# A quantised cross-attention and feed-forward kernel: activations transposed by DMA in place of TensorE

## The diff under test

The f16 tile is transposed by a DMA from SBUF to SBUF that ScalarE issues right after it has written the tile. In batch 0 a tile takes two such DMAs, one for each half of the contraction dimension, in batch 1 one; the order of the blocks of batch 0 in `XYh` changes with it. TensorE's transposes, their PSUM banks and ScalarE's copies are gone, and with them the semaphores `tp_ready` and `q1_ready`; TensorE waits for the landing of the DMAs instead. ScalarE's loop over the steps of batch 0 is written out, and TensorE's loop takes in the two steps that stood behind it.

```diff
@@ q1T
-            n, h = NT // 2 + k // 2, k % 2
+            n, h = NT // 2 + k % (NT // 2), k // (NT // 2)
@@ semaphores
+        q1_in = [sem("q1_in0"), sem("q1_in1")]
+        turned = [32, 16]
+        def q1_landed(t):
+            return turned[0] * min(t // 2 + 1, MT // 2) + turned[1] * max(t // 2 + 1 - MT // 2, 0)
@@ SyncE
-            wait(sp, tp_ready, 4 * MT)
+            sp.wait_ge(q1_in[1], q1_landed(2 * MT - 1))
             sp.dma_start(TT[0], cent_t.rearrange("p k c -> p (k c)")).then_inc(cent_in, 16)
@@ ScalarE
             def to_f16(t, s):
                 wait(act, u8_ready, t + 1)
-                wait(act, tp_ready, 2 * t - 2)
-                apart(act, t)
+                if t >= 2:
+                    act.wait_ge(q1_in[s], q1_landed(t - 2))
                 act.activation(xqs[s], xu[s], ACT.Identity, bias=col(NZI1)).then_inc(xq_ready, 1)
-            def place_q1T(b, t, m, s):
...
+            def turn(t, s):
+                b, m = t // MT, t % MT
+                act.wait_ge(xq_ready, t + 1)
+                if b == 0:
+                    for h in range(2):
+                        act.dma_start_transpose(
+                            XYh[:, NT // 2:NT, 2 * MB + h * MB + m * P:2 * MB + h * MB + (m + 1) * P],
+                            xqs[s][:, h * MB:(h + 1) * MB]).then_inc(q1_in[s], 16)
+                else:
+                    if m == 0:
+                        act.wait_ge(q1_in[1 - s], q1_landed(t - 1))
+                    act.dma_start_transpose(q1T1[:, :, m * P:(m + 1) * P], xqs[s]).then_inc(q1_in[s], 16)
@@ ScalarE, pairs of tiles of batch 0
                 to_f16(2 * j, 0)
+                turn(2 * j, 0)
                 to_f16(2 * j + 1, 1)
+                turn(2 * j + 1, 1)
                 if j == 0:
                     dequant_ctx(j, j, 0)
-                place_q1T(0, 2 * j, 2 * j, 0)
                 if j == PEEL - 2:
                     dequant_ctx(j + 1, j + 1, 0)
-                if j % 2 == 0:
-                    root(2 * j + 2, 0, 2)
-                    place_q1T(0, 2 * j + 1, 2 * j + 1, 1)
-                else:
-                    place_q1T(0, 2 * j + 1, 2 * j + 1, 1)
-                    root(2 * j + 2, 0, 2 if j < PEEL - 1 else 1)
+                root(2 * j + 2, 0, 2 if j < PEEL - 1 else 1)
@@ TensorE
-            def transposes(t, s):
...
+            def q1_tiles(t):
+                for s in range(2):
+                    pe.wait_ge(q1_in[s], q1_landed(t - 2 + s))
-            for t in range(PEEL):
-                transposes(t, t % 2)
             def batch0(frac):
+                q1_tiles(PEEL)
                 for n in range(PEEL):
-                    if n == 0:
-                        pe.wait_ge(q1_ready, 2 * PEEL)
                     pe.wait_ge(q2_ready, 2 * n + 2)
                     group(0, n, 0, n, n, frac)
-                    if n % 2 == 1:
-                        for s in range(2):
-                            transposes(PEEL + n - 1 + s, s)
-                pe.wait_ge(q1_ready, 2 * MT)
+                q1_tiles(MT)
...
             def batch1(frac):
-                pe.wait_ge(q1_ready, 4 * MT)
+                q1_tiles(2 * MT)
```

More of the change, by code:

```diff
@@ L160, in bass_xattn_ffn @@
         ps = [ctx.enter_context(nc.psum_tensor(f"ps{i}", [P, G], F32)) for i in range(8)]
-        ps_t = [[ps[4 + 2 * s + h][:, :].bitcast(F16).rearrange("p (k m) -> p k m", m=P) for h in range(2)] for s in range(2)]
         (x_in0, x_in1, c_in0, c_in1, par_in, xt_in0, xt_in1, misc_in, asg_in, cent_in, w_in0, w_in1, stats_in, stats_saved,
@@ L169, in bass_xattn_ffn @@
         xt_in = [xt_in0, xt_in1]
+        q1_in = [sem("q1_in0"), sem("q1_in1")]
+        turned = [32, 16]
+        def q1_landed(t):
+            return turned[0] * min(t // 2 + 1, MT // 2) + turned[1] * max(t // 2 + 1 - MT // 2, 0)
         consts, const_step, const_ready = [sem(n) for n in "consts const_step const_ready".split()]
-        stat_step, var_ready, root_ready, rstd_step, inv_ready, u8_ready, xq_ready, tp_ready, q1_ready = [
-            sem(n) for n in "stat_step var_ready root_ready rstd_step inv_ready u8_ready xq_ready tp_ready q1_ready".split()]
+        stat_step, var_ready, root_ready, rstd_step, inv_ready, u8_ready, xq_ready = [
+            sem(n) for n in "stat_step var_ready root_ready rstd_step inv_ready u8_ready xq_ready".split()]
         cu8_ready0, cu8_ready1, q2_ready, attn_ready, y_ready, acc_ready = [
@@ L462, in to_f16 @@
                 wait(act, u8_ready, t + 1)
-                wait(act, tp_ready, 2 * t - 2)
-                apart(act, t)
+                if t >= 2:
+                    act.wait_ge(q1_in[s], q1_landed(t - 2))
                 act.activation(xqs[s], xu[s], ACT.Identity, bias=col(NZI1)).then_inc(xq_ready, 1)
-            def place_q1T(b, t, m, s):
[L469 to L475, removed]
-                    else:
-                        dst, src = q1T1[:, 8 * h:8 * h + 8, bass.ts(m, P)], ps_t[s][h]
-                    act.activation(dst, src, ACT.Copy).then_inc(q1_ready, 1)
+            def turn(t, s):
[10 more added lines that the diff above has]
+                    act.dma_start_transpose(q1T1[:, :, m * P:(m + 1) * P], xqs[s]).then_inc(q1_in[s], 16)
             def dequant_ctx(T, slot, free):
@@ L559, in step0 @@
                 to_f16(MT + i, s)
+                turn(MT + i, s)
                 for p in range(2):
@@ L566, in step0 @@
                         dequant_ctx(T, (2 * s + 2 + p) % 4, group_no(0, T - 4, 1) + (not peeled))
-                    if p == 0:
-                        place_q1T(1, MT + i - 1, i - 1, 1 - s)
             to_f16(MT, 0)
+            turn(MT, 0)
             quant_ctx(PEEL, halves=(1,))
@@ L574, in _ @@
             step0(1, 1, peeled=True)
-            with act.Fori(1, MT // 2 - 1) as j:
-                for s in range(2):
-                    step0(2 * j + s, s)
-            step0(MT - 2, 0)
+            for i in range(2, MT - 1):
+                step0(i, i % 2)
             step0(MT - 1, 1, last=True)
-            place_q1T(1, 2 * MT - 1, MT - 1, 1)
             quant_ctx(NT + 1)
@@ L1226, in batch0, with step0 @@
                     group(0, n, 1, n, n, frac)
-                    if n == PEEL // 2:
-                        transposes(MT, 0)
-                def step0(i, s, last=False):
+                def step0(i, s):
                     attention(0, 2 * i, 0, 2 * s, frac)
[L1232 to L1236, removed]
+                    attention(0, 2 * i + 1, 1, 2 * s + 1, frac)
+                with pe.Fori(1, MT // 2) as j:
                     for s in range(2):
                         step0(2 * j + s, s)
-                step0(MT - 2, 0)
-                step0(MT - 1, 1, last=True)
             def batch1(frac):
-                pe.wait_ge(q1_ready, 4 * MT)
+                q1_tiles(2 * MT)
                 attention(1, 0, 0, 0, frac, between=lambda: mean(0))
```

## The program it belongs to

```python
def fake_quant(x, scale, zp):
    q = jnp.clip(jnp.round(x / scale + zp), 0.0, 255.0)
    return (q - zp) * scale

# x (2, 1024, 2048), ctx (2, 2048, 2048), both f32
x = x + jnp.matmul(fake_quant(layernorm(x), s1, z1), fake_quant(ctx, s2, z2))
n = layernorm(x)
hits = softmax(n @ centroids.T / 0.1) > 0.01
dense = n @ weight.T + bias
x = x + where(any(hits, 1)[:, None] & any(hits, 0)[assignments][None, :], dense, 0)
```

## The kernel as it stood

| | |
|---|---|
| time, median of 3 (lowest to highest) | 1090.05 us (1088.63 to 1093.12) |
| the profiled execution's span | 1087.0 us |
| busy: TensorE products and transposes | 959.7 us, 88% |
| busy: VectorE | 638.9 us, 59% |
| busy: ScalarE | 340.4 us, 31% |
| busy: GpSimd | 202.3 us, 19% |
| DMA, mean over the span | 96 GB/s |

### Its profile

One profiled execution on the slowest core, in us unless ns is written; L12 is line 12 of the kernel. 1 busy time (PEld: TensorE's weight loads), 2 busy tenths in 40 slices (PEclk: granted clock), 3 DMA queues, 4 the chain that ended last, 5 costly groups with the idle time before them and its releaser, 6 DMA issues.

```text
span 1087.0 us, 13955 instructions
## 1 busy us (share of the span) xinstructions
PE 959.7 (88%) x5076; PEld 452.8 (42%) x5076; DVE 638.9 (59%) x940; ACT 340.4 (31%) x332; POOL 202.3 (19%) x106
## 2 busy tenths in 40 slices
PE   1689998798868759718999999999999999999998
PEld 1344443333344325403444444444444444444443
DVE  7786663797994789517873453453443543543433
ACT  4767775877823235202211011011011011011000
POOL 0023332663342445860000000000000000000000
PEclk9899999899998869959999999999999999999999
DMA  7858863554621101201221021011011011010000
GB/s 302 311 204 277 288 226 137 195 198 152 210 78 39 39 0 7 83 10 39 87 88 58 29 68 58 29 58 68 29 58 68 29 58 50 36 68 29 19 29 29
DMA packets 30627, 104.32 MB, mean 96 GB/s; under 512 B 3584, under 2 KB 3584, under 8 KB 28416
## 3 DMA queue, kind: packets, MB, share of 16 engines
q1 hardware_dynamic: 30272, 103.31, 27.3%
q0 software_dynamic: 320, 0.54, 0.5%
HBM read 87.04 MB, written 16.79 MB: 96 GB/s over the span
## 4 chain that ended last, share of the span: by engine, by line
PE 66%; DVE 10%; POOL 9%; issue 8%; ACT 4%; DMA 3%; DVEq 0%; POOLq 0%; ACTq 0%; SPq 0%
PE ps L1314 18%; PE ps L1316 18%; PE ps L1315 18%; PE ps L1175 12%; POOL acc L407 3%; DVE XY L839 2%; POOL RQ L438 2%; DMA RQ<-in_assign_b 2%; DVE XY L793 1%; DVE RX L834 1%; DVE XY L775 1%; DVE bnst L727 1%; POOL R L440 1%; PE ps L1158 1%; ACT XY L478 1%
## 5 line engine op out<-in xcount | busy, mean ns | idle before, releaser
L1314 PE MATMUL ps<-XY,R 128*128 128x512 f16 x1024 | 392.1, 383 | 13.5 <-DVE R L966 11.6
L1315 PE MATMUL ps<-XY,R 128*128 128x512 f16 x1024 | 391.9, 383 | 0.0
L1316 PE MATMUL ps<-XY,R 128*128 128x512 f16 x1024 | 391.5, 382 | 0.0
L670 ACT ACTIVATE acc<-ps,rsel,osc 128x512 f32<-128x512 f32 x63 | 48.7, 777 | 498.5 <-PE ps L1316 432.7
L1109 DVE TENSOR_TENSOR acc<-acc,RQ 128x512 f32<-128x512 f32 x63 | 43.4, 689 | 241.3 <-ACT acc L670 241.3
L1314 PEld LDWEIGHTS ps<-XY,R 128*128 128x128 f16 x1024 | 101.1, 99 | 135.4 <-issue 9.3
L1316 PEld LDWEIGHTS ps<-XY,R 128*128 128x128 f16 x1024 | 101.0, 99 | 123.3 <-issue 4.5
L1315 PEld LDWEIGHTS ps<-XY,R 128*128 128x128 f16 x1024 | 100.9, 99 | 120.1 <-issue 3.9
L1175 PE MATMUL ps<-R,RQ 128*128 128x512 f16 x512 | 114.7, 383 | 21.8 <-ACT RQ L486 13.8
L363 POOL PARTITION_ALL_REDUCE wst<-wst x16 | 8.5, 531 | 490.7 <-DVE wst L962 467.5
L1175 PEld LDWEIGHTS ps<-R,RQ 128*128 128x128 f16 x512 | 49.6, 99 | 86.9 <-DVE XY L775 19.8
(11 more groups left out here) (157 smaller groups left out, 912.8 us busy)
## 6 DMA issues: line engine op xcount, KB each, us to landing
RC<-in_ctx_t SPq DMA_DIRECT2D x64, 512.0 KB, 4.3
XY<-in_x SPq DMA_DIRECT2D x16, 1024.0 KB, 7.5
XY<-in_xT SPq DMA_DIRECT2D x32, 512.0 KB, 5.5
out_t<-RQ SPq DMA_DIRECT2D x64, 256.0 KB, 2.1
RC<-in_w_t SPq DMA_DIRECT2D x8, 1024.0 KB, 5.0
R<-in_w_t SPq DMA_DIRECT2D x8, 1024.0 KB, 6.1
RX<-row_stats SPq DMA_DIRECT2D x1, 2048.0 KB, 7.4
RX<-in_cent_t SPq DMA_DIRECT2D x1, 512.0 KB, 4.1
```

The source lines that it names most:

```text
L670: act.activation(t_out[g % 2], ps[banks[s][g]][:, :], ACT.Identity, scale=osc[:, s, :], bias=bcol(o)).then_inc(masked_ready, 1)
L1314: pe.matmul(acc, w_hi[s][:, k, :], hi, start=(k == 0), stop=False)
L1315: pe.matmul(acc, w_hi[s][:, k, :], lo, start=False, stop=False)
L1316: return pe.matmul(acc, w_lo[s][:, k, :], hi, start=False, stop=(k == NK - 1))
```

## Timing with the edit

Slower: a run takes 3.6% more time than it did.

The changed kernel takes 1126.96 us (median of 4, 1125.44 to 1139.63) against 1089.78 us before: 1.0363 times as long, 95% interval 1.0329 to 1.0397. The span of its profiled execution is 1123.9 us.

| us from the start | before | after | later by |
|---|---|---|---|
| first round of products starts | 39.36 | 57.68 | 18.3 |
| second round starts | 63.44 | 91.27 | 27.8 |
| products of batch 1 start | 169.25 | 205.86 | 36.6 |
| end of the span | 1087.0 | 1123.9 | 36.9 |

A forecast was written before the change was run, and what follows sets the result against it. ScalarE was taken to set the pace until 63 us, TensorE from there to 169 us. Issues 8 us plus last landing 4.3 us minus saved transposes 7.1 us gave about 5 us slower: 1096 us, range 1075 to 1118 us.

The forecast's parts named there:

- the 5 us that were summed up: Whole kernel: 8 us of issues plus 4.3 us of last landing minus 7.1 us of saved transposes, about 5 us slower.
- the price of an issue: ScalarE's queue, per tile: issuing the transposes holds it 3 us, an estimate between 0.33 and 5.3 us.
- the upper bound: ScalarE's issue of one tile: 16 blocks of 128x128, each pushed by itself at 0.33 us, hold it 5.3 us.
- 8 us: ScalarE in the preamble: a pair of tiles costs 6.0 us in place of 3.9, so four pairs add 8 us.
- The square root of tiles 6 and 7: ScalarE, batch 0: ready at 47.3 but ran at 52.76; with plain-priced issues the preamble ends 5.4 us sooner.
- The last landing: End of the preamble: the last transpose's landing adds some 4.3 us, as a transfer of that size takes.
- room in the steady stretch: Steady stretch: ScalarE has room for 3 us a step; eight transposes leave TensorE's path, saving 7.1 us.
- The way to the other side: Issues cheap, ScalarE runs ahead, 5.4 and 7.1 us saved: 1078 us; chance of faster by over 0.5%: 0.37.

## Review

### Why the prediction was wrong

The kernel became 3.6% slower: 36.9 us by the profiles, 27.8 us until the second round of products and 8.8 us from there to batch 1. The main cause is that a transposing DMA holds ScalarE's queue while it is issued, 71.7 us for the 16 tiles, in place of about 31 us of copies (16 x 1.94 us). Up to the second round, at 91.27 us, 41.1 us of these holds lie on the chain of work that ended last; in the kernel before, 7.8 us of ScalarE's copies did.

With plain copies in the same rows of 256 bytes the holds are 31.3 us and the kernel took 1103.7 us, 1.0132 times the time before; the stretch from the second round to batch 1 was then as long as before (105.5 against 105.8 us). With plain copies of the same bytes in rows of 4096 bytes the holds are 7.8 us and the kernel took 1088.0 us, 0.9975 times the time before. So about 2.3% are the transposing itself. About 1.6% are the small rows, by their issue and their late landing; in batch 0 the number of DMAs a tile changed along with the rows, and no run separates the two. With long rows the work that TensorE and ScalarE are spared and the cost of the DMAs cancel.

- The direction, slower rather than faster, was the likelier one by the prediction, and it held. The time, 1126.96 us, is outside the range of 1075 to 1118 us, and the loss some seven times the 5 us that were summed up. (That sum gives 1095 us, not the 1096 us stated. And the stretch in which TensorE sets the pace moved 204 to 288 GB/s by the slices up to 163 us, not 198 to 288. Neither changes the outcome.)
- **The step that failed: the price of an issue, taken as 3 us a tile between 0.33 and 5.3 us.** In batch 0 it was 5.35 us a tile (42.8 / 8), at the upper bound, and up to 7.17. The eight tiles thus hold ScalarE 27.3 us longer than their copies did (42.8 - 15.5), where the prediction had 8 us. The second round is 27.8 us late. Other waits moved too, so it is in part chance that the two numbers lie so close.
- The reason behind the upper bound was wrong as well. It took the issue to grow with the blocks of 128x128, 16 a tile, each pushed by itself. The shortest issue of a DMA of half a tile took 1.25 us and that of a whole tile 1.33 us, so it hardly grows with the blocks. What lengthens it is the loads in flight: with SyncE's loads held back, a tile of two DMAs held ScalarE 2.65 us; with the transposes issued by SyncE, the tile right behind loads took 6.05 to 8.97 us and the next one 2.7 to 3.1 us.
- The square root of tiles 6 and 7 was to come 5.4 us sooner where issues are cheap. In the changed kernel it came 20.1 us later, at 72.83 us in place of 52.76. It stood ready at 65.4; ahead of it in ScalarE's order were the 6.69 us issue of tile 4, the conversion and the 2.65 us issue of tile 5, and the widening of a context tile. Where the issues were cheap, with plain copies in rows of 4096 bytes, it came at 48.58, 4.2 us sooner: this part of the reasoning was right.
- The last landing, taken as 4.3 us on top of the issues, was smaller. The last transposing DMA of batch 0 landed 3.24 us after its issue began, and the second round, at 91.27 us, starts 2.0 us after that issue ended (89.29).
- The second step that failed: that ScalarE has room in the steady stretch, so that 7.1 us of transposes are saved there. An issue took 3.6 us a tile (28.9 / 8), more than the 3 us assumed, and up to 6.30 us, with ScalarE's order fixed: the context behind it is widened late, and TensorE waits up to 4.66 us at a time. After such waits part of its products ran at the lower clock, so its work in the stretch fell by 2.6 us only. The stretch became 8.8 us longer, not 7.1 us shorter. With batch 0 left to TensorE and batch 1 alone transposed by DMA, the kernel took 1098.2 us, which is this loss by itself.
- The way to the other side, 1078 us with issues at a plain one's price, was too good as well. With issues of 0.5 us (plain copies in rows of 4096 bytes) the time was that of the kernel before: the landing of the last tile, 8.5 us after its issue, stands where ScalarE's copy stood, and 4.0 us of the 6.5 us saved on TensorE are lost to waits.

Moving the issue to SyncE gave back half of the loss (1109.7 us), though in an order of the queue that held two tiles back for some 8 us; a better order was not tried. Holding the loads back gave nothing (1130.0 us): in batch 0 the holds were nearly halved, from 42.8 to 23.2 us, but the context came late. Why the issue of a transposing DMA takes longer with loads in flight, none of these runs shows. Loads are not enough by themselves: in the changed kernel the first of a tile's two DMAs was mostly issued in 1.25 to 1.41 us among loads too, while the second one took up to 5.41 us, and two of the eight issues of batch 1 took 1.33 us while the DMA engines moved 274 and 339 GB/s.

The Trainium skill, DMA: Bandwidth & Descriptors, in its section "Issuing engines are not separate DMA queues", says that the time to initiate a DMA is "usually small relative to the DMA itself". For the rows of 4096 bytes the trace agrees (0.5 us of the 5 to 8 us from issue to landing). For the transposes it does not: with few loads in flight, one DMA of half a tile holds the queue 1.25 us of the 3.2 us from issue to landing, and in the changed kernel such a hold took up to 5.41 us.

### What to carry to other kernels

Price a DMA by the time for which its issue holds the queue that issues it, read from a trace under the load it will run in, and not by its bytes: here the same 512 KB held ScalarE 0.5 us in rows of 4096 bytes and up to 7.2 us as a transpose. An engine whose copies are on the path is not freed by issuing the DMA that replaces them; look at what stands next in its order. And count the landing that takes a copy's place on the path: with the DMA engines 70% busy before the change, copies in rows of 256 bytes landed after 9 to 10 us in batch 0, and even in rows of 4096 bytes the last tile took 8.5 us.

### What the runs showed of the hardware

- Two transposing DMAs of 256 KB hold their queue 2.65 us with few loads in flight, and right behind loads up to 7.17 us on ScalarE's queue and 8.97 us on SyncE's. The shortest hold was 1.25 us for one DMA of 256 KB and 1.33 us for one of 512 KB, so the shortest hold hardly grows with the size.
- Plain copies from SBUF to SBUF in rows of 256 bytes landed 9 to 10 us after their issue (median) in batch 0, against 6.6 to 7.8 us in rows of 4096 bytes, their packets took 3.8% of the DMA engines' time over the span against 2.0%, and the kernel took 1.6% longer. The Trainium skill, DMA: Bandwidth & Descriptors, section "Why small descriptors are slow (HBM only)", has it that transfers from SBUF to SBUF do not suffer from small descriptors; among these loads they did, and the measurement decides.
- TensorE's waits cost twice. After one of 4.66 us the changed kernel's next 64 products took 16.44 us in place of 13.98, with a mean granted clock of 0.85: part of them at 1.2 GHz in place of 2.4.
